# Spreading a matmul accumulation evenly over the turns of a fused scan

**Profile.** One profiled execution on the slowest core, in us unless ns is written; L12 is line 12 of the kernel. 1 busy time (PEld: TensorE's weight loads), 2 busy tenths in 40 slices (PEclk: granted clock), 3 DMA queues, 4 the chain that ended last, 5 costly groups with the idle time before them and its releaser, 6 DMA issues.

```text
span 1189.0 us, 14505 instructions
## 1 busy us (share of the span) xinstructions
PE 1023.1 (86%) x4822; PEld 516.1 (43%) x4822; DVE 821.6 (69%) x1389; ACT 590.2 (50%) x1204; POOL 554.0 (47%) x550
## 2 busy tenths in 40 slices
PE   4776789999983999999996899999999999788573
PEld 3454455554442555554442343444444343333131
DVE  5779889980346644443107688888988888898984
ACT  3567878860223111111136647666675766667541
POOL 0000000000120000000007889989898998999993
PEclk9685789999996999999997999999999999888888
DMA  8758888940000000000012333334333343344441
GB/s 279 233 195 285 285 290 303 316 169 1 1 1 10 1 1 1 1 1 1 18 47 80 126 109 138 126 120 142 115 130 130 124 142 118 126 133 142 138 138 37
DMA packets 64383, 141.18 MB, mean 119 GB/s; under 512 B 8744, under 2 KB 13616, under 8 KB 64304
## 3 DMA queue, kind: packets, MB, share of 16 engines
q1 hardware_dynamic: 64304, 140.22, 35.3%
HBM read 137.57 MB, written 2.62 MB: 118 GB/s over the span
## 4 chain that ended last, share of the span: by engine, by line
PE 24%; POOL 15%; issue 9%; DVE 2%; ACT 1%; POOLq 0%; ACTq 0%; DVEq 0%
PE bank L1601 9%; PE bank L697 9%; POOL z L1755 6%; POOL z L1763 3%; POOL big L1755 3%; PE bank L1571 2%; POOL big L1763 1%; PE bank L1586 1%; POOL big L1739 1%; PE bank L1577 1%; PE bank L1612 1%; DVE bank L1802 1%; POOL mst L1729 1%; PE bank L1551 1%; PE bank L1548 1%
## 5 line engine op out<-in xcount | busy, mean ns | idle before, releaser
L1755 POOL TENSOR_TENSOR z<-big 128x512 f32<-128x512 f32 x184 | 228.8, 1272 | 11.1 <-PE bank L1601 10.6
L1601 PE MATMUL bank<-z,ident 128*128 128x512 f32 x368 | 188.4, 645 | 37.0 <-DVE z L1809 30.8
L729 PE MATMUL bank<-z,big 128*128 128x388 bf16 x1024 | 171.1, 329 | 18.2 <-DVE z L798 18.2
L1713 ACT ACTIVATE bank<-big,alog 128x512 f32<-128x512 f32 x256 | 166.4, 685 | 40.1 <-DVE big L1791 24.1
L697 PE MATMUL bank<-big,z 128*128 128x512 fp8e4 x768 | 173.6, 379 | 1.0 <-PEq L705 1.0
L437 PE MATMUL bank<-big,z 128*128 128x512 fp8e4 x672 | 161.9, 387 | 0.2 <-DVE big L625 0.2
L514 ACT ACTIVATE z<-z 128x1024 f32<-128x1024 uint32 x128 | 134.7, 1054 | 40.1 <-DVE q_mem L554 39.8
L1802 DVE TENSOR_TENSOR_SCAN bank<-bank,state,z 128x512 f32<-128x512 f32 x94 | 116.7, 1282 | 40.9 <-POOL z L1755 17.5
L729 PEld LDWEIGHTS bank<-z,big 128*128 128x128 fp8e4 x1024 | 99.7, 97 | 89.4 <-DVE z L798 18.4
L625 DVE CAST big<-bank 128x1024 fp8e4<-128x1024 bf16 x96 | 117.1, 1221 | 26.0 <-PE bank L461 24.8
L1601 PEld LDWEIGHTS bank<-z,ident 128*128 128x128 f32 x368 | 72.7, 205 | 132.2 <-issue 59.0
(11 more groups left out here) (205 smaller groups left out, 1265.7 us busy)
## 6 DMA issues: line engine op xcount, KB each, us to landing
z<-in_adj_dram SPq DMA_DIRECT2D x128, 512.0 KB, 4.8
big<-bc_rows SPq DMA_DIRECT2D x256, 256.0 KB, 3.4
out_dram<-q_mem SPq DMA_DIRECT2D x8, 256.0 KB, 2.5
z<-in_L_gnn_conv_w_dram SPq DMA_DIRECT2D x1, 512.0 KB, 3.6
bc_rows<-big SPq DMA_DIRECT2D x8, 64.0 KB, 3.0
win<-in_L_gnn_w_in_dram SPq DMA_DIRECT2D x1, 256.0 KB, 2.7
wout<-in_L_gnn_w_out_dram SPq DMA_DIRECT2D x1, 128.0 KB
big<-in_L_gnn_W_dram SPq DMA_DIRECT2D x1, 64.0 KB, 1.8
```

The costliest lines, as they stand in the source:

```text
L729: last = nc.tensor.matmul(bank[r % 8][:, 0:ZW], at8[:, r, jb, :], z2[:, jb, 0:ZW], start=(jb == 0), stop=(jb == T - 1))
L1601: nc.tensor.matmul(Y[h][:, :], ident[:, :], w_pairs[pair(t)][h], start=first_of_chunk(t), stop=last_of_chunk(t)).then_inc(m["summed"], 1)
L1713: nc.scalar.activation(decay(t, h)[:, :], own(c)["dt"][h], ACT.Exp, scale=Aneg[:, h, n:n + 1])\
L1755: nc.gpsimd.tensor_tensor(w_pairs[pair(t)][h], own(c)["dtu"][h], bs[t % BUFS], ALU.mult)\
```

**Timings so far.**

| what | value |
| --- | --- |
| median of 3 runs | 1191.34 us (1191.09 to 1192.95) |
| profiled execution, its own time | 1191.09 us |
| its span | 1189.0 us |
| busy in the span | PE 1023.1, DVE 821.6, ACT 590.2, POOL 554.0 us |
| PE busy in 740-780, 780-820, 820-860, 860-900 us | 40.00, 37.43, 38.68, 38.75 us of 40 |
| PE busy in 900-940, 940-980, 980-1020 us | 38.44, 39.00, 36.56 us of 40 |
| PE busy in 1020-1060, 1060-1100, 1100-1140 us | 28.89, 34.23, 25.06 us of 40 |
| POOL busy in 740-780, 780-820, 1020-1060, 1060-1100 us | 39.55, 36.40, 39.61, 39.92 us of 40 |
| granted TensorE clock, 700 to 1020 us | 1.00 |

**Computes.**

```python
h = relu(adj @ x @ gcn_w + gcn_b)
h = layernorm(h) * ln_g + ln_b
xz = h @ w_in                           # 256 columns of xc, 256 of z
u = silu(conv4(xc) + conv_b)
dbc = u @ w_xp
dt = softplus(dbc[:, :8] @ w_dt + b_dt); B, C = dbc[:, 8:24], dbc[:, 24:]
dA = exp(dt[:, :, None] * A); dBu = dt[:, :, None] * B[:, None, :] * u[:, :, None]
hst = dA * hst + dBu;  ys = hst @ C     # a scan over 4096 rows, 16 states
out = layernorm(x + ((ys + u * D_skip) * silu(z)) @ w_out)
```

**Patch.** TensorE runs the 96 ax products of chunk c+3 in turns 0 to 14 of chunk c, six or seven in a turn, at the head of the turn, ahead of the sums and of the preparation steps. ScalarE copies the bank in turn 15 of chunk c and no longer in turn 1 of chunk c+1. The products, their order and their bank are the same.

```diff
--- before.py
+++ after.py
@@ -1894,16 +1894,14 @@
                         pe_prep(pe, k, step)
                     for t in range(TN):
                         c, n = t // S, t % S
+                        if c + 3 < NC and n < 15:
+                            pe_ax(pe, c + 3, n * 32 // 5, (n + 1) * 32 // 5)
                         for s in sums_at(t):
                             pe_sum(pe, s)
                         if n == 11 and c:
                             pe_out(pe, c - 1)
                         for k, step in steps(PE_STEPS, t):
                             pe_prep(pe, k, step)
-                        if n >= AX_FROM and c + 3 < NC:
-                            pe_ax(pe, c + 3, AX_N * (n - AX_FROM), AX_N * (n - AX_FROM + 1))
-                        if n == 0 and 1 <= c < NC - 2:
-                            pe_ax(pe, c + 2, AX_N * (S - AX_FROM), 3 * T)
                     for s in sums_at(TN) + sums_at(TN + 1) + sums_at(TN + 2):
                         pe_sum(pe, s)
                     pe_out(pe, NC - 1)
@@ -1927,8 +1925,8 @@
                         act_main(act, t)
                         for h in range(NH if t else 0):
                             act_keep(act, t - 1, h)
-                        if n == 1 and 1 <= c < NC - 2:
-                            act_prep(act, c + 2, "ax")
+                        if n == 15 and c + 3 < NC:
+                            act_prep(act, c + 3, "ax")
                         if n == 15 and c:
                             act_out(act, c - 1)
                         for k, step in steps(ACT_STEPS, t):
@@ -1983,7 +1981,6 @@
 
         POOL_C = (1, 3, 4, 6, 8, 10, 11, 13)
         SP_P, SP_LN = 12, 13
-        AX_FROM, AX_N = 9, 12
         PE_STEPS = [("h", -3), ("hT", 0), ("z0", 1), ("z1", 2), ("x0", 3), ("x1", 5), ("dbc", 8), ("dt0", 9), ("dt1", 10)]
         ACT_STEPS = [("h", -2), ("hn", 0), ("hT", 1), ("z0", 2), ("z1", 3), ("x0", 5), ("silu", 7), ("stage", 9),
                      ("dt0", 10), ("dt1", 11), ("exp", 11), ("p", SP_P), ("ln", SP_LN)]
```

**Forecast.** The prediction took TensorE's work, about 65.8 us of a period, as the bound; with 0.6 us of waits 66.4 us instead of 68.5, 2.1 us for each of four chunks, 8.4 us in all, giving 1183 us, range 1176.5 to 1191.5.

**Effect.** The edit cost 1.4% of the run time.

The changed kernel took 1211.62 us (median, 1211.02 to 1212.73), the kernel before 1192.14 us on the same chip; the ratio is 1.0145, with a 95% interval of 1.0101 to 1.0188. It is slower, and outside the range that was forecast.

What follows compares the result with a forecast made beforehand.

Steps and rivals of the forecast that it cites:

- TensorE is late at the end of the chunk: End of a chunk: 96 ax products, 20.8 us, stand before the next chunk's n = 1 sums, so TensorE reaches the last sums late.
- GpSimd stands 3.60 us for it: Early in the chunk: GpSimd waits 3.60 us for the scan's state copy; four long periods lose some 3.7 us each.
- VectorE's gate: End of the chunk: VectorE's gate waits 1.62 us for TensorE's last sums, and the state copy GpSimd needs is behind it.
- the period can fall to TensorE's work, 65.8 us, and to 66.4 us with 0.6 us of waits: Chunks with ax products: period falls from 68.5 to 66.4 us, 2.1 us for each of four chunks, 8.4 us in all.
- turns 1 to 8 are not free: Turns 1 to 8: they carry some 10 us more ax products, where a convolution half takes 3.43 us, twice.
- the gain at the end of the chunk: End of a chunk: it carries some 10 us less ax work once the products are spread over turns 0 to 14.
- The rival that the prediction named: Mid-chunk: late TensorE holds up ScalarE's exponentials and the scans, 1 us in each of five chunks, 1196 us; slower 0.13.

**Why the prediction was wrong.**

**The main cause.** Here ax products are the matmuls of `adj @ x` for a chunk three further on, and dbc is the product from which dt, B and C of the next chunk come. The change made the kernel slower because it put 45 of the 96 ax products of a chunk, 9.7 us at 0.216 us each (2.60 us for 12), on TensorE between the chunk's first sum (in turn 1) and dbc (in turn 8). And dbc has a deadline: ScalarE copies it in turn 9, between two turns' exponentials, and works strictly in order. Of those 9.7 us only a part fell into TensorE's waits, so the way from the first sum to dbc grew from 23.97 to 30.42 us, and the way to the end of dt1, two products further, from 34.1 to 40.7 us. ScalarE stood 6.15 us for dbc (0.61 us before) and 2.35 and 1.51 us for dt0 and dt1 behind it, VectorE then waited 4.05, 2.49 and 2.75 us for exponentials, and GpSimd, which sets the pace when nothing holds it, waited for the states behind the scans. Each of chunks 1 to 4 became 4.2 to 5.5 us longer, 20.8 us in all; with what chunk 5 gained (3.6 us) and the last stretch lost (3.4 us) this is the bulk of the 19.5 us between the medians. With the 38 ax products of just the six turns ahead of dbc moved to other turns, and the same work done, the kernel took 1191.1 us against 1191.2 us for the kernel before; with these products left out it took 1180.9 us.

**That TensorE is late at the end of the chunk and that GpSimd stands 3.60 us for it: true in effect, small, and by another path than was said.** The prediction let the delay go through VectorE's gate, which waits 1.62 us for the last sums. Counted from GpSimd's pair at line 1739, the product behind that stand starts 2.6 us sooner after the change (17.70 us, then 15.14 us), but the gate only 0.4 us sooner (11.11, then 10.71 us). The rest is ScalarE: before, it stood 5.25 us in turn 1 for the last twelve ax products, whose bank it copies, and only then came to the exponentials and to the state copy that GpSimd needs. ScalarE's timeline before:

```profile
781.99 0.58 ACT L1622 COPY big<-bank 128x512 f32<-128x512 f32 x1 [5.25 <-PE bank L697]
...
783.15 1.30 ACT L1713 ACTIVATE bank<-big,alog 128x512 f32<-128x512 f32 x2
784.37 0.27 ACT L1695 COPY state<-big 128x1 f32<-128x1 f32 x2
```

The wait for the last ax products is gone after the change, which copies the bank in turn 15. Turn 0 of chunk 5, rid of its ax group, gave back 3.6 us. That gain was real, and what mid-chunk lost was larger.

**That the period can fall to TensorE's work, 65.8 us, and to 66.4 us with 0.6 us of waits: this step failed.** It took a busy sum for the limit of the period. TensorE's matmuls in the period were the same after the change (65.96 us busy before; 67.39 to 68.66 us after, the more where the clock was low), yet the period went to 72.8 to 74.0 us. The sum itself was no obstacle: with the same products placed outside turns 3 to 8 the period was 67.1 us. What limits the chunk is when single results arrive. The ax products have no deadline until the end of the chunk; z0, z1, x0, x1, dbc, dt0 and dt1 form a chain of alternating steps of TensorE and ScalarE with a turn for each. The Trainium skill, in "Perfetto Trace Analysis", section "Identifying the Most-Contended Engine", takes occupancy as the measure and advises to work on the engine with the most of it first, with a warning about TensorE's busy share. Here TensorE's share was the highest before the change (86%) and is 85% after it, in a slower kernel; the measurement says that between these two kernels the order of its work decided, not the amount.

**That turns 1 to 8 are not free: seen, and not followed.** The prediction noted that some 10 us of ax products came into turns 1 to 8, where a convolution half takes 3.43 us, twice. It then let the gain at the end of the chunk stand against it, as if time on one engine could be shifted freely. Two readings of the kernel before would have priced it. ScalarE waited 0.61 us for dbc, so there was no slack left; and TensorE's waits between the chunk's first sum and dbc were 0.68, 0.64 and 1.25 us, 2.6 us together. 9.7 us of new work less 2.6 us of waits is 7.1 us as an estimate; 6.45 us was measured.

**The rival that the prediction named was the right mechanism, at a fifth of its size.** It said that a late TensorE in mid-chunk could hold up ScalarE's exponentials and with them the scans, for 1 us in each of five chunks, 1196 us. The term measured 4.2 to 5.5 us in each of four chunks.

**What the prediction did not have: the old place of the ax groups filled a hole.** In turn 15 TensorE waits for a product that hangs on the softplus steps, in which ScalarE stands 3.83 us for VectorE in both kernels. Before, TensorE was busy until then with ax groups, that of turn 14 from 768.44 to 771.03 us, right ahead of the sum. Now TensorE waits 5.0 us and is granted half the clock for the sums behind it. This is a small part of the loss: with 16 matmuls that nobody reads in the hole, the clock stayed at 1.00 and the period of chunk 2 went from 74.0 to 72.7 us; and in the run without the ax products of turns 3 to 8 the hole and the low clock were there unchanged while the period was 65.6 us. The Trainium skill, in "TensorE: Matmul & The Clock Gate", Part 1, says that the array runs at 1.2 or at 2.4 GHz by how busy the engine has been of late; the trace agrees, with 3.78 us for the sum after the wait of 4.99 us and 1.98 us with the wait filled.

**What stays open.** The last stretch, from GpSimd's pair in chunk 6 to the end, took 83.3 us before and 86.7 us after. The last sums ran in 3.70 us before and 5.40 us after, and the output matmuls in 2.05 and 3.60 us, so the clock at the very end makes 3.2 us of it. That stretch measured 84.4, 87.1, 85.6 and 84.4 us in the four other runs, one profile each, without a relation to their ax order. Whether the change has a part in it was not tried. No run changed what stands ahead of dbc and left what stands ahead of x0 and x1 as it was, so how the loss is divided among these steps is not shown; the trace has the longest of ScalarE's waits for TensorE at dbc. Nor was the new place of ScalarE's copy of the bank tried by itself; it stood in turn 15 in the two runs that took the whole loss back, so it is not the main cause.

**What to carry to other kernels.**

Work without a deadline belongs where its engine waits for something anyway, not evenly over time; before spreading it, find on the same engine the results that another, strictly ordered engine waits for, and read how long it waits for each now. A wait above zero, even one of 0.61 us as here, means that the consumer has no slack left: by what the result came later (5.3 us) the period grew (5.5 us), while a busy sum over the period shows nothing of it. Look also for a strictly ordered engine that stands for the last piece of the work itself, as ScalarE did here for 5.25 us. A dense stretch at the end of a chunk may be filling a hole that comes from somewhere else.

**What the runs showed of the hardware.**

The wait of 5.0 us before the slow sums cost little by itself. In the run without the ax products of turns 3 to 8, with the clock at the lower level over the next matmuls (3.78 us in place of 1.98, 2.12 us in place of 1.46), the period was still 65.6 us, 0.8 us above the 64.8 us of chunks without ax work; in the changed kernel, where TensorE had 38 products more to do, filling the wait brought at most 1.3 us of 74.0. That a low granted clock goes together with a slower kernel was therefore no sign of the cause: the mean granted clock of the profiled execution was 0.918 in the fastest of the six kernels, at 1180.9 us, and 0.925 in the slowest, at 1211.6 us.
